# Recurrence, feed-forward and second layer in one block, with the front of the second layer's first two batches ahead of the recurrence's end

## The edit

One function, `recur_and_second_layer`, replaces the two, with one program per engine and no boundary between the recurrence and the second layer. The buffers of the second layer lie over the feed-forward's buffers and weights, and its PSUM tiles over the six feed-forward banks and the two recurrence banks. The first three token tiles (384 tokens) of batches 0 and 1 are taken as units 0 and 1 before the recurrence has ended; the fourth tiles of both form unit 2, and from batch 2 on a batch is one unit. For units 0 and 1 the statistics of the second norm are made on ScalarE, and the inverse roots of both norms by a chain of small GpSimd operations with `pow`. The last 64 tokens of batches 0 to 2 are loaded out of SBUF. The decays are made at the end of `prepare`.

```diff
-            recur_and_feed_forward(nc, io, scr, c)
-        second_layer(nc, io, scr, c, out)
+            recur_and_second_layer(nc, io, scr, c, both, weights, out)
...
+                def powers():                                     # DVE, end of prepare
+                    dve.wait_ge(gamma_in, 16)
+                    dve.memset(dec_t[:, 0:1], 1.0)
+                    dve.tensor_tensor_scan(dec_t[:, 1:L], c.gamma[:, :].to_broadcast([P, L - 1]), ones[:, 0:1].to_broadcast([P, L - 1]),
+                                           1.0, ALU.mult, ALU.mult).then_inc(powers_ok, 1)
...
+    def sync(sp):
+        def first_in(b):
+            sp.wait_ge(y_out, 16 * (b + 2))
+            sp.dma_start(w_in[b][:, 0:EARLY], scr["W"][b, :, 0:EARLY]).then_inc(in_ok[b], 16)
+            sp.dma_start(fac_in[b][:, :], scr["fac"][b, :, :]).then_inc(in_ok[b], 16)
+            sp.dma_start(xf_in[b][:, :, :], scr["xf"][b, :, :].rearrange("(t p) d -> p t d", p=P)).then_inc(in_ok[b], 16)
+        def last_segment(b):
+            sp.dma_start(w_in[b][:, L - SEG:L], seg_w[(NSEG - 1) % 2][b * H:b * H + H, :, 0, :]).then_inc(late_in[b], 16)
...
+            if n == SLOTS - 1:
+                sp.wait_ge(gl_ok, NB * SLOTS)
...
+                first_in(0)
+                first_in(1)
...
+        sp.wait_ge(w_saved, NPH + 1)
+        for b in range(INS):
+            last_segment(b)
+        store(NSEG - 1, (NSEG - 1) % 2)
+        for k in range(2, B + 4):
+            when(k + 1, load_batch)
+            when(k - 4, store_out)
...
+    def vector(dve):                                              # behind the loop of the recurrence
+        past_state(0, 0)
+        scores(0, 0)
+        past_state(0, 1)
+        sums(0, 0)
...
+        scale1(2)
+        scores(0, 2)
+        sums(0, 2)
+        stats2(2)
+        scores(1, 0)
...
+    def gpsimd(pool):
+        def inverse(squares, mean, rs, nm, done):                 # units 0 and 1, both norms
+            n = slice(0, NT - 1)
+            link(pool.tensor_scalar(var[:, n], squares[:, n], 1.0 / D, LN_EPS, ALU.mult, ALU.add))
+            link(pool.tensor_tensor(rs[:, n], var[:, n], half, ALU.pow))
+            link(pool.tensor_tensor(guess[:, n], rs[:, n], rs[:, n], ALU.mult))
+            link(pool.tensor_tensor(guess[:, n], guess[:, n], var[:, n], ALU.mult))
+            link(pool.tensor_scalar(guess[:, n], guess[:, n], -0.5, 1.5, ALU.mult, ALU.add))
+            link(pool.tensor_tensor(rs[:, n], rs[:, n], guess[:, n], ALU.mult))
+            pool.tensor_tensor(nm[:, n], mean[:, n], rs[:, n], ALU.mult).then_inc(done, 1)
...
+        gates(last)
+        hidden_rest(last, 0)
+        outputs(0)
+        weight_terms()
+        hidden_rest(last, 1)
+        outputs(1)
+        hidden_rest(last, 2)
+        inverse1(0)
+        hidden_rest(last, 3)
...
+    def scalar(act):                                              # behind the 16 batches of the feed-forward
+        ranks_copied()
+        effective_copied()
+        total1(0)
+        squares1(0)
+        save_w(28)
+        lay_r(30)
...
+        project(0, 0)
+        total2(1)
+        squares2(1)
+        result(last)
+        save_w(29)
+        lay_r(31)
+        project(0, 1)
+        norm2(1)
+        project(0, 2)
+        normed(1)
+        project(1, 0)
+        project(1, 1)
+        save_w(30)
+        project(1, 2)
+        save_w(31)
+        total1(2)
+        squares1(2)
...
+    def tensor(pe):                                               # behind the 16 batches of the feed-forward
+        ranks_turned()
+        effective()
+        outputs(0)
+        squares_turned()
+        output(last.back(1))
+        outputs(1)
+        second(last, 0)
...
+        second(last, 3)
+        normed(0)
+        biased()
+        project(0, 0)
+        output(last)
+        project(0, 1)
+        running(0, 0)
```

More of the change, by code:

```diff
@@ L39, in build @@
     with ExitStack() as ctx:
-        c = constants(nc, ctx)
+        weights = ExitStack()
+        c = constants(nc, ctx, weights)
         with ExitStack() as both:
@@ L62, in constants @@
     c.tri = sb("tri", [P, P])
-    c.w_hi = sb("w_hi", [P, NW, P], F32R)
-    c.w_lo = sb("w_lo", [P, NW, P], F32R)
+    c.w_hi = weights.enter_context(nc.sbuf_tensor("w_hi", [P, NW, P], F32R, side="right"))
+    c.w_lo = weights.enter_context(nc.sbuf_tensor("w_lo", [P, NW, P], F32R, side="right"))
     c.w3 = sb("w3", [P, NB, P])
@@ L761, in _ @@
                 ins.then_inc(peak_tr, 1)
+                pe.wait_ge(powers_ok, 1)
+                pe.wait_ge(r_in, B + 1)
+                for n in range(NT):
+                    ins = nc.tensor.transpose(ps_s[:, n, :], dec_t[:, n * P:(n + 1) * P], c.ident[:, :])
+                ins.then_inc(dec_tr, 1)
 class Slot:
@@ L780, in row, with recur_and_second_layer @@
         return bass.ds(self.count(1), 1)
-def recur_and_feed_forward(nc, io, scr, c):
-    ctx = ExitStack()
+def recur_and_second_layer(nc, io, scr, c, ctx, weights, out):
     SLOTS = B
@@ L1251, in second_layer, with sb, sem, bank @@
-def second_layer(nc, io, scr, c, out):
-    ctx = ExitStack()
+    def sb(name, shape, dt=F32):
+        return ctx.enter_context(nc.sbuf_tensor(name, shape, dt))
+    def sem(name):
+        return ctx.enter_context(nc.semaphore(name))
+    def bank(name, shape):
+        return ctx.enter_context(nc.psum_tensor(name, shape, F32))
+    def when(b, stage, *more):
+        if 0 <= b < B:
+            stage(b, *more)
+    def reuse(eng, done, count):
+        if count > 0:
+            eng.wait_ge(done, count)
@@ new lines, in recur_and_second_layer @@
+    seg_p = [c.first_p, sb("r_p1", [P, G, DH, SEG])]
+    tok_p = [c.first_pt, sb("r_pt1", [P, G, SEG, DH])]
+    seg_k = [c.first_k, sb("r_k1", [P, G, DH, SEG])]
+    blk_k = [c.first_kb, sb("r_kb1", [P, G, BSEG, DH, BLK])]
+    seg_r = [c.first_r, sb("r_r1", [P, DH, G, SEG])]
+    seg_w = [sb(f"r_w{u}", [P, DH, G, SEG]) for u in range(2)]
+    pg = [sb(f"r_pg{q}", [P, PH, VG, BLK, DH + 1]) for q in range(2)]
+    kw = sb("r_kw", [P, VG * DH, BLK])
+    gain = sb("r_gain", [P, VG * DH])
+    rec = [bank(f"r_rec{q}", [P, L]) for q in range(2)]
@@ new lines, in recur_and_second_layer, with fb @@
+    w_of = [r[:, 0:VG * TPH].rearrange("p (a t) -> p a t", t=TPH) for r in rec]
+    state = [r[:, VG * TPH:VG * TPH + VG * DH] for r in rec]
+    ffn = ExitStack()
+    def fb(name, shape, dt=F32):
+        return ffn.enter_context(nc.sbuf_tensor(name, shape, dt, side="right"))
+    x_f, x_t = c.first_x, c.first_xt
+    e_f = fb("f_e", [P, NB, L])
+    h_h, h_l = fb("f_hh", [P, NB, L], F32R), fb("f_hl", [P, NB, L], F32R)
+    h_f = fb("f_h", [P, NB, L])
+    g_h, g_l = fb("f_gh", [P, NB, L], F32R), fb("f_gl", [P, NB, L], F32R)
@@ new lines, in recur_and_second_layer @@
+    x_h, x_l = fb("f_xh", [P, L], F32R), fb("f_xl", [P, L], F32R)
+    a_f = fb("f_a", [P, NB, L])
+    b_f = fb("f_b", [P, NB, L])
+    g_f = fb("f_g", [P, NB, L])
+    y_t = sb("f_y", [P, NT, P])
+    banks = bank("f_ps", [P, RING, L])
+    ring = [banks[:, i, :] for i in range(RING)]
+    z1_at = [ring[(2 * j) % RING] for j in range(NB)]
+    z2_at = [ring[(2 * j + 1) % RING] for j in range(NB)]
+    y_at = ring[8 % RING]
+    h2_at = [ring[(9 + o) % RING] for o in range(NB)]
+    h1_at = [ring[(13 + o) % RING] for o in range(NB)]
@@ new lines, in recur_and_second_layer @@
+    seg_in = [sem(f"r_seg_in{u}") for u in range(2)]
+    w_out = [sem(f"r_w_out{u}") for u in range(2)]
+    p_laid, k_laid, r_laid, w_saved = sem("r_p_laid"), sem("r_k_laid"), sem("r_laid"), sem("r_w_saved")
+    m1_ok, w_ok, m2_ok, gain_ok, s_ok = sem("r_m1_ok"), sem("r_w_ok"), sem("r_m2_ok"), sem("r_gain_ok"), sem("r_s_ok")
+    x_in, xt_in = sem("f_x_in"), sem("f_xt_in")
+    xh_ok, xl_ok = sem("f_xh_ok"), sem("f_xl_ok")
+    z1_mm, z2_mm, h1_mm, h2_mm, y_mm = sem("f_z1_mm"), sem("f_z2_mm"), sem("f_h1_mm"), sem("f_h2_mm"), sem("f_y_mm")
@@ new lines, in recur_and_second_layer, with over, several @@
+    tile = [P, NT, P]
+    ffn.close()
+    weights.close()
+    def over(name, shape):
+        return ctx.enter_context(nc.sbuf_tensor("l1_" + name, shape, F32, side="right"))
+    def several(n, name, shape):
+        return [over(f"{name}{i}", shape) for i in range(n)]
+    xnT, kv, oT = several(XTS, "xnT", tile), several(2, "kv", [P, 2, HW]), several(2, "oT", tile)
+    qs, qdT, o_in, past = several(2, "qs", [P, 2 * HW]), several(2, "qdT", tile), several(2, "o_in", tile), several(2, "past", tile)
@@ new lines, in recur_and_second_layer, with as_tile, step @@
+    sd1, sd2 = sb("l1_sd1", [P, NT]), sb("l1_sd2", [P, NT])
+    rs1, rs2 = sb("l1_rs1", [P, NT]), sb("l1_rs2", [P, NT])
+    nm1, nm2 = sb("l1_nm1", [P, NT]), sb("l1_nm2", [P, NT])
+    def as_tile(ap):
+        return ap.rearrange("p (t d) -> p t d", t=NT)
+    ps_q, ps_y, ps_kv, ps_x = (as_tile(ring[i]) for i in range(4))
+    ps_s = banks[:, 4:6, :]
+    ps_o, ps_m = (as_tile(r[:, :]) for r in rec)
```

(296 more changed lines are left out.)

1367 lines of the change are left out of this document (631 added, 736 removed).

## What the kernel has to compute

```python
x = L0_attn_x                                   # [16, 512, 128]
xn = layernorm(x)
static = xn @ W.T
k = rmsnorm(xn by head) * k_norm_w              # 16 heads of 8
for t in range(512):                            # one state S per batch and head
    S = lam * S
    S = S + beta * outer(k[t], v[t] - k[t] @ S) # v = -static, beta = -(tanh(eta) * (1 - lam) / 8)
    o[t] = k[t] @ S
h = silu((xn @ w1.T) * s1) * ((xn @ w2.T) * s2) # 128 -> 512
h = gelu((h @ h1.T) * t1); h = gelu((h @ h2.T) * t2)
x = x + layernorm(static + o) * w + b + (h @ w3.T) * s3

xn = layernorm(x)
q, k, v = xn @ Wq.T + bq, xn @ Wk.T + bk, xn @ Wv.T + bv
scores = (q @ k.T per head) * tril * gamma ** row
x = x + (scores @ v) @ Wo.T + bo + xn @ W.T + b + (xn @ V_r) @ C.T
```

## Where the time went without the edit

| what | value |
|---|---|
| time, median of 3 runs | 871.85 us (870.01 to 872.77) |
| the profiled execution's own time | 873.66 us |
| its span in the profile | 871.9 us |
| PE busy | 755.0 us (87%) |
| DVE busy | 752.9 us (86%) |
| POOL busy | 612.5 us (70%) |
| ACT busy | 586.8 us (67%) |
| mean granted clock of TensorE | 0.938 |

### Its profile

One profiled execution on the slowest core, in us unless ns is written; L12 is line 12 of the kernel. 1 busy time (PEld: TensorE's weight loads), 2 busy tenths in 40 slices (PEclk: granted clock), 3 DMA queues, 4 the chain that ended last, 5 costly groups with the idle time before them and its releaser, 6 DMA issues. The chain is left out here.

```text
span 871.9 us, 12729 instructions
## 1 busy us (share of the span) xinstructions
PE 755.0 (87%) x3425; PEld 533.4 (61%) x3425; DVE 752.9 (86%) x1411; ACT 586.8 (67%) x1320; POOL 612.5 (70%) x570
## 2 busy tenths in 40 slices
PE   3878887488999999999999999941399999999997
PEld 2434443266877877778877777841256666666664
DVE  5989898699999999999899989996279898989885
ACT  6877774568777878877777877620666666666631
POOL 3677778477686787766868767500489898989872
PEclk9999897679999999999999999985599999999998
DMA  5577553600612406161160050112312121313000
GB/s 151 192 239 239 195 204 120 177 13 13 133 36 63 104 3 132 36 133 36 36 132 24 13 132 24 49 36 68 104 34 89 58 89 58 95 52 97 12 26 25
DMA packets 135200, 75.68 MB, mean 87 GB/s; under 512 B 73962, under 2 KB 117612, under 8 KB 135148
## 3 DMA queue, kind: packets, MB, share of 16 engines
q1 hardware_dynamic: 134092, 74.58, 30.7%
q10 hardware_dynamic: 1056, 0.52, 0.2%
HBM read 39.96 MB, written 33.55 MB: 84 GB/s over the span
## 5 line engine op out<-in xcount | busy, mean ns | idle before, releaser
L970 POOL TENSOR_TENSOR f_hl<-f_h,f_hh 128x512 fp32r<-128x512 f32 x64 | 82.5, 1293 | 88.1 <-ACT f_hh L1084 88.1
L1377 POOL TENSOR_TENSOR l_kv<-l_qkv 128x1024 f32<-128x1024 f32 x64 | 124.9, 1952 | 25.0 <-PE l_ps_s L1598 22.2
L1163 PE MATMUL f_ps<-f_gh,w_hi 128*128 128x512 f32 x256 | 104.4, 408 | 6.9 <-POOL f_gl L970 6.9
L951 DVE TENSOR_REDUCE r_rec<-r_pg 128x64 f32<-128x576 f32 x128 | 97.4, 761 | 7.2
L1163 PE MATMUL f_ps<-f_hh,w_hi 128*128 128x512 f32 x256 | 102.3, 400 | 0.4 <-ACT f_b L1073 0.4
L1516 DVE TENSOR_TENSOR l_qs<-l_ps_s,l_qd 128x1024 f32<-128x1024 f32 x64 | 78.4, 1225 | 23.4 <-issue 10.5
L978 POOL TENSOR_TENSOR f_g<-f_a,f_b 128x512 f32<-128x512 f32 x64 | 81.9, 1291 | 16.3 <-ACT f_b L1073 16.3
L959 DVE TENSOR_REDUCE r_gain<-r_kw 128x128 f32<-128x512 f32 x128 | 87.8, 686 | 4.4
L970 POOL TENSOR_TENSOR f_gl<-f_g,f_gh 128x512 fp32r<-128x512 f32 x64 | 82.3, 1298 | 3.3 <-ACT f_gh L1079 3.3
L1522 DVE TENSOR_REDUCE l_o_in<-l_qs 128x128 f32<-128x1024 f32 x64 | 77.5, 1211 | 0.6
L1165 PE MATMUL f_ps<-f_gl,w_hi 128*128 128x512 f32 x192 | 77.6, 404 | 0.0
(11 more groups left out here) (199 smaller groups left out, 2079.8 us busy)
## 6 DMA issues: line engine op xcount, KB each, us to landing
scratch_xnT<-p_xnT SPq DMA_DIRECT2D x16, 256.0 KB, 2.0
scratch_K<-p_kout SPq DMA_DIRECT2D x16, 256.0 KB, 2.3
scratch_fac<-p_fac SPq DMA_DIRECT2D x16, 256.0 KB, 2.0
scratch_R<-p_rr SPq DMA_DIRECT2D x16, 256.0 KB, 2.8
scratch_P<-p_pp SPq DMA_DIRECT2D x16, 256.0 KB, 2.6
first_x<-scratch_xnT SPq DMA_DIRECT2D x16, 256.0 KB, 2.8
first_xt<-in_L_attn_x_dram SPq DMA_DIRECT2D x16, 256.0 KB, 3.0
scratch_W<-r_w SPq DMA_DIRECT2D x16, 256.0 KB, 3.7
```

Source lines behind the costliest of these rows:

```text
L951: dve.tensor_reduce(w, pg[q][:, at, :, :, :], AX.X, ALU.add).then_inc(w_ok, 1)
L970: pool.tensor_tensor(lower, full, upper.bitcast(F32), ALU.subtract).then_inc(done, 1)
L1163: nc.tensor.matmul(bank, c.w_hi[:, weights[k], :], upper[k], start=k == 0, stop=False)
L1377: pool.tensor_tensor(dst, k, v, ALU.mult).then_inc(kv_ok, 1)
```

## Forecast, written ahead of the run

Where the change acts, one chain was taken to bound the kernel: VectorE's recurrence up to 601.3, then TensorE's pace. The terms, 29 - 4 - 1 - 3 = 21 us less, gave 851 us, range 841 to 862.

## On the chip

Change in run time: -3.4%.

The time falls from 870.9 us (median of 4 runs, 868.85 to 872.77) to 840.6 us (median of 4, 839.79 to 844.28): a ratio of 0.9656, with a 95% interval of 0.9639 to 0.9672, or 30.4 us less. The profiled execution took 839.79 us itself, with a span of 838.1 us.

The account below looks back on a forecast made before the run.

Parts of the forecast that it names:

- the main mechanism: Weights and three quarters of batches 0 and 1's fronts move into the idle stretch before the recurrence's end; no boundary.
- The hole ahead of the second layer is filled: Behind the recurrence: first scores of batches 0 and 1 follow at once, near 603, up to 33 us earlier.
- Batch 2 is the limit, 27 to 31 us to be won: Second layer's start: batch 2's scores start near 638 to 642 instead of 668.6, 27 to 31 us less.
- Stalls of 3 to 5 us in the recurrence, from copies that queue behind new work: Recurrence: ScalarE's phase copies queue behind norms, projections and the feed-forward's last result, costing 3 to 5 us.
- The decays at the end of the first block, 1 us more: End of the first block: making the decays there costs 1 us.
- A low clock and more front work in the second layer, 2 to 3 us: Second layer's start: TensorE has more front work left for each batch and a low clock, costing 2 to 3 us.
- 29 less for the fronts: Sum's gain for batch 2's earlier scores at the second layer's start, estimated at 27 to 31 us.

Follow-up runs that it names:

- the first trace of before: The kernel before, unchanged, in the first of its two traces, taken beside the prediction: span 871.9 us.

## Review

### Why the prediction was right or wrong

The change takes the second layer's front for three quarters of batches 0 and 1 during the recurrence, and the time fell from 870.9 to 840.6 us. The main cause is that front work: with both fronts held back until the recurrence had ended, and all else as changed, the kernel took 873.4 us, and with one of them early 863.1 us. The forecast was 851 us, 841 to 862; it had the main mechanism right and missed the time by 10 us, in what it took off again.

- **The hole ahead of the second layer is filled. Right.** The forecast had the first scores right behind the recurrence: they start 0.1 us behind its last state, where they came 35 us behind it.
- **Batch 2 is the limit, 27 to 31 us to be won. Right in its path, high in its size.** The forecast argued that six early tiles can't hide the fourth tiles' and batch 2's own chain. It put batch 2's first scores 37 to 41 us behind the recurrence's last copy, and they came 37.8 us behind it. In the kernel before that distance is 64 us, so 26 us were won, not 27 to 31. The miss is in the kernel before. The forecast used 16 us as a batch's period, but its scores start 14.4 us apart per batch (63 distances from 636.6 to 862.7, four to a batch), so batch 2's stand at 665.3, not at 668.6. That error made the gain 3 us too large.
- **Stalls of 3 to 5 us in the recurrence, from copies that queue behind new work. Wrong, and this is the main step that failed.** VectorE may overwrite a phase's result only once ScalarE has copied it out, and the forecast priced late copies at 4 us. No copy came late. The nearest was that of phase 29, done at 580.55 us, 0.27 us before VectorE's write that needs it. So the queue did bring the copies near their deadline, but the cost was nothing. What the forecast didn't look for was the other side of the same wait: the kernel before had 2.7 to 3.9 us of such waits inside the recurrence, and they vanished. The recurrence is 2.6 to 3.8 us shorter. Together the term is off by 6.6 to 7.8 us.
- **Why those waits vanished** is shown in part. They are absent, and the recurrence lasts 434.1 us, in all four traced kernels with the changed program, also in the one with both fronts held back; so the early fronts are not the cause. ScalarE makes a copy at fixed places in the feed-forward's order, so a slower feed-forward makes late copies. Moving one copy ahead of three activations in the kernel before took 1.9 us off its time and 1.7 to 2.8 us off its recurrence: the waits were on the path. Giving the kernel before only the changed placing of feed-forward buffers brought its matmuls from 233 to 227 ns apart and took 3.1 us off; the changed kernel has the 227 ns too. But in the one traced execution of that kernel 2.6 us of waits remained. TensorE's clock fell there twice inside the feed-forward, and two batches took 3.2 us longer together, which can account for them. That placing alone removes the waits is therefore likely and not shown, nor that its 3.1 us are the same ones as in the 30.
- **The decays at the end of the first block, 1 us more. Not seen.** The first block ended 1.2 to 2.8 us earlier instead, and in the eight traces its end, taken at the recurrence's first product, lies anywhere from 159.9 to 163.4 us, with before's own two at 161.8 and 163.4; the 1 us is below what can be told.
- **A low clock and more front work in the second layer, 2 to 3 us. Wrong too.** From batch 2's first scores to the end the kernels agree within 0.3 to 1.1 us. In the first trace of before the granted clock was at half (1.2 of 2.4 GHz) from 583 to 614 and from 617 to 634 us; TensorE did nothing from 583 to 606. In the changed kernel it was at half from 586 to 600, where TensorE was busy 8.0 of 13.6 us, and full from there to 835: in the 16.7 us behind 601.3 TensorE was busy 11.8 us instead of 6.6. The Trainium skill, TensorE: Matmul & The Clock Gate, in "What's actually happening", says that the throttled state is the default and that activity lifts it. The idle stretch of before at half clock and the full clock of the busier stretch agree with that.

In the changed kernel, ScalarE's copy of phase 29 and VectorE's write that needs it done:

```profile
580.17 0.38 ACT L1481 ACTIVATE r_w<-r_rec 128x256 f32<-128x256 f32 x1
580.82 0.36 DVE L1151 SCALAR_TENSOR_TENSOR r_rec<-r_rec,lam,r_gain 128x128 f32<-128x128 f32 x1
```

In the sum, with the measured value behind each term: 29 less for the fronts (26), 4 back for stalls (none, and 2.6 to 3.8 more gained), 1 back for the decays (within the spread), 3 back for clock and leftover work (none, 0.3 to 1.1 gained). The first term was too high by 3, which hid part of the error in the others.

How much of the second front's 22 us (with one front early batch 2's scores came 60.0 us behind the last copy, with both 37.8) is its own work and how much the clock was not separated. That the gain needs the moved work is shown: the fused kernel without early fronts is no faster than the three blocks, 873.4 against 871.3 us. Loading the last segment from DRAM instead of SBUF moved batch 2's scores by 1.5 us; the kernel's median rose by 3.1 us to 843.6, too little to be told from the spread of these runs.

### What to carry to other kernels

When a pipeline is filled behind a serial stage, measure from that stage's end to the first item that comes in full rhythm, and take the rhythm from the trace: what is taken ahead is worth what that distance loses. A second item taken ahead can be worth more than the first (22 against 10 us here), as one alone left VectorE idle for 18 us in the middle. Fusing without moving work ahead brought no net gain here. Before pricing new stalls in a queue, look whether the stage has such stalls already: what speeds up the queue's other work can remove them, and here their absence was worth 3 to 4 us where 3 to 5 had been feared.

### What the runs showed of the hardware

The same fp32r matmuls, 128x512 at the full granted clock and in the same order, start 227 ns apart with one placing of their buffers and banks and 233 ns with another, on the same chip; the changed kernel, which has the first placing, also shows 227. The Trainium skill, TensorE: Matmul & The Clock Gate, "Wait — 56ns, not 53.3ns?", gives 215.7 ns for back-to-back matmuls of 512 columns at the higher clock; here the measurements, 227 and 233, decide. Which of SBUF placing and PSUM tensor makes the difference was not tried apart.

GpSimd's `pow` on 128x3 values took 0.85 to 0.88 us, where the other operations of that chain took 0.19 to 0.20; a whole chain of seven took 2.5 us, and the recurrence shows no wait beside it.
